# The last rotation of odd tiles on VectorE, and two steps of the exit moved forward

**Profiler page.** The page is one execution under the profiler, slowest core; times in us unless marked ns, Lnnn a source line. Parts: engine busy times, 40 slices in busy tenths (PEclk is TensorE's granted clock), DMA queues, the critical chain, the costliest instruction groups (busy, mean ns, idle before and its releaser), DMA issues.

```text
span 627.1 us, 12913 instructions
## 1 busy us (share of the span) xinstructions
PE 590.5 (94%) x4144; PEld 503.2 (80%) x4144; DVE 467.3 (75%) x815; ACT 372.1 (59%) x866; POOL 404.9 (65%) x404
## 2 busy tenths in 40 slices
PE   5999999999999989598999699899999999999997
PEld 5788888888888879598989588688888888888884
DVE  5599999999999887974557455475777777777773
ACT  4677777777777625385665676654444444444441
POOL 4577675767676744758567870086777777777940
PEclk9999999999999999698999899899999999999999
DMA  7111212121212005243323120017955556555401
GB/s 239 43 52 51 75 50 75 50 75 50 75 50 75 1 1 132 53 102 102 69 68 68 35 67 2 0 51 164 205 141 132 133 146 151 146 135 133 121 1 67
DMA packets 40526, 53.15 MB, mean 85 GB/s; under 512 B 7601, under 2 KB 29617, under 8 KB 40497
## 3 DMA queue, kind: packets, MB, share of 16 engines
q1 hardware_dynamic: 40496, 52.78, 32.5%
HBM read 43.06 MB, written 1.31 MB: 71 GB/s over the span
## 4 chain that ended last, share of the span: by engine, by line
PE 74%; POOL 12%; issue 7%; ACT 3%; DVE 2%; DMA 1%; SPq 0%; DVEq 0%; POOLq 0%
PE ps L1258 19%; PE ps L1260 18%; PE ps L1259 18%; POOL qkT L498 6%; PE ps L1323 5%; PE ps L1311 5%; POOL sw L494 5%; PE ps L1338 5%; PE ps L1468 1%; POOL resid L505 1%; PE ps L1479 1%; ACT probs L607 1%; POOL qkT L494 1%; DMA resid<-in_x 1%; PE ps L1530 0%
## 5 line engine op out<-in xcount | busy, mean ns | idle before, releaser
L509 POOL TENSOR_TENSOR w_hi<-w_raw,ones 128x256 fp32r<-128x256 f32 x80 | 76.0, 949 | 73.8 <-PE ps L1260 73.8
L1136 DVE TENSOR_TENSOR wqkv_lo<-tq,wqkv_hi 128x512 fp32r<-128x512 f32 x80 | 71.8, 935 | 62.1 <-ACT wqkv_hi L797 62.1
L797 ACT ACTIVATE wqkv_hi<-tq 128x512 fp32r<-128x512 f32 x80 | 46.6, 625 | 76.4 <-PE ps L1260 73.8
L511 POOL TENSOR_TENSOR w_lo<-w_raw,w_hi 128x256 fp32r<-128x256 f32 x80 | 84.3, 1054 | 6.3
L430 POOL TENSOR_TENSOR probs<-probs,rsum 128x512 f32<-128x512 f32 x32 | 49.4, 1545 | 53.2 <-DVE rsum L918 53.2
L1200 DVE TENSOR_TENSOR tq<-tq,cwb 128x512 f32<-128x512 f32 x64 | 71.9, 1161 | 0.8 <-ACT tq L788 0.6
L788 ACT ACTIVATE tq<-ps,hbias 128x512 f32<-128x512 f32 x72 | 49.6, 689 | 33.5 <-PE ps L1260 32.8
L902 DVE SCALAR_TENSOR_TENSOR cT_lo<-c_raw,nclT,cT_hi 128x256 fp32r<-128x256 f32 x64 | 65.6, 1063 | 1.2 <-ACT cT_hi L587 1.1
L1258 PE MATMUL ps<-xT_hi,w_hi 128*128 128x512 f32 x160 | 64.1, 401 | 1.9 <-ACT tq L788 1.0
L1260 PE MATMUL ps<-xT_hi,w_lo 128*128 128x512 f32 x160 | 64.0, 400 | 0.0
L1259 PE MATMUL ps<-xT_lo,w_hi 128*128 128x512 f32 x160 | 63.6, 398 | 0.0
(11 more groups left out here) (211 smaller groups left out, 1723.3 us busy)
## 6 DMA issues: line engine op xcount, KB each, us to landing
cwb<-cw_scratch SPq DMA_DIRECT2D x64, 256.0 KB, 3.9
c_raw<-in_keys_t SPq DMA_DIRECT2D x32, 256.0 KB, 2.6
w_raw<-in_L_ffn_w SPq DMA_DIRECT2D x64, 128.0 KB, 3.3
sw<-tq SPq DMA_DIRECT2D x56, 128.0 KB, 2.3
wraw<-in_L_attn_qkv_w SPq DMA_DIRECT2D x24, 128.0 KB, 2.4
w_raw<-in_L_ffn_sw SPq DMA_DIRECT2D x16, 128.0 KB, 2.5
resid<-in_x SPq DMA_DIRECT2D x2, 512.0 KB, 5.1
wraw<-in_L_attn_out_w SPq DMA_DIRECT2D x8, 128.0 KB, 2.6
```

The costliest lines, as they stand in the source:

```text
L509: nc.gpsimd.tensor_tensor(hi, raw, one, ALU.mult).then_inc(s["ffn_hi_ready"], 1)
L511: return nc.gpsimd.tensor_tensor(lo, raw, f32(hi), ALU.subtract)
L1136: nc.vector.tensor_tensor(h_lo[par][:, cols], hid[par][:, cols], f32(h_hi[par][:, cols]), ALU.subtract)\
```

**Old kernel.**

| | us |
|---|---|
| median of 3 runs | 627.2 (626.67 to 627.75) |
| profiled execution, its own time | 628.84 |
| its span in the profile | 627.1 |
| TensorE busy in the span | 590.5 (94%) |
| VectorE busy | 467.3 (75%) |
| ScalarE busy | 372.1 (59%) |
| GpSimd busy | 404.9 (65%) |

**Task.**

```python
x = x + xattn(layernorm(x), ctx)        # cross attention: 32 batches, 32 queries, 257 keys, 16 heads of 16
x = x + attn(layernorm(x))              # self attention with rotary positions, 16 heads of 64
x = x + ffn(layernorm(x))               # 2 shared MLPs and 64 routed experts, top 8

# in attn
def rot(t):                             # on q and k
    t0, t1 = t[..., 0], t[..., 1]
    r0 = t0 * cos - t1 * sin
    r1 = t1 * cos + t0 * sin
q, k = rot(q), rot(k)
attn = softmax(q @ k.T / 8)
x = x + (attn @ v) @ out_w + out_b
```

**Patch.** The set `DVE_PIECES` gains pieces 15, 23 and 31, the last pieces of tile steps 1, 3 and 5. GpSimd skips them, and VectorE rotates them at the end of its tile step, behind `add_out`. At the exit VectorE's `add_out(TT - 3, 0)` stands ahead of `stream3_lo(1)` instead of behind it, and TensorE's `hidden_half(1, 3, 0)`, with its two waits, ahead of `stream_t(4)` and `stream_t(5)`. The condition `not meanwhile` goes; no call of `tile_step` passes that argument.

```diff
--- before.py
+++ after.py
@@ -43,7 +43,7 @@
 SLOTS = 4
 PIECES = STEPS * HP
 XTB, OTB, VB, QB = 5, 2, 3, (6, 7, 0, 1)
-DVE_PIECES = (1, 3, 5, 7)
+DVE_PIECES = (1, 3, 5, 7, 15, 23, 31)
 LN_STEPS = 6
 EXP_SET, SILU_SET = "natural_log_exp_and_others", "silu_and_others"
 
@@ -532,7 +532,8 @@
             add_bias(1)
             for t in range(TT - 2):
                 for n in range(HP + 4 * t, HP + 4 * t + 4):
-                    rotate(n)
+                    if n not in DVE_PIECES:
+                        rotate(n)
                 if t + 2 < TT - 1:
                     add_bias(t + 2)
 
@@ -1069,8 +1070,10 @@
                 if t > 0:
                     mixed_lo(t - 1)
                 probabilities(t, (lambda: tile_lo((t + 3) // 2)) if t in (1, 3) else meanwhile)
-                if t > 0 and not meanwhile:
+                if t > 0:
                     add_out(t - 1)
+                if t % 2:
+                    rotate(HP + 4 * t + 3)
 
             dve.wait_ge(s["xb_ready"], 1)
 
@@ -1120,8 +1123,8 @@
             mixed_lo(TT - 3)
             probabilities(TT - 2)
             stream3_lo(0)
+            add_out(TT - 3, 0)
             stream3_lo(1)
-            add_out(TT - 3, 0)
             below_max(TT - 1)
             probabilities(TT - 1)
             mixed_lo(TT - 2)
@@ -1584,11 +1587,11 @@
             stream_t(3)
             pe.wait_ge(s["w2_ready"], 2)
             out_half(1, 1, 0).then_inc(s["y_half"], 1)
-            stream_t(4)
-            stream_t(5)
             pe.wait_ge(s["silu_done"], 2)
             pe.wait_ge(s["w1_ready"], 4)
             hidden_half(1, 3, 0)
+            stream_t(4)
+            stream_t(5)
             pe.wait_ge(s["x3T_ready"], len(X3))
             pe.wait_ge(s["x2_ready"], TT)
             hidden_half(0, 0, 1)
```

**Effect.** The edit saved 0.97% of the run time.

| | before | changed |
|---|---|---|
| median, us | 627.48 (625.32 to 628.53, 6 runs) | 621.19 (619.53 to 623.57, 6 runs) |
| ratio, 95% interval | | 0.9903 (0.9875 to 0.9931) |
| span of the profiled execution, us | 627.1 | 621.8 |

The kernel became 6.3 us faster, 1.0%. The profiled executions, of 628.84 and 623.57 us, are both at the long end of their kernel's runs, and their spans differ by 5.3 us. The page of the changed kernel: TensorE's low-clock slice at 282 to 298 us (an 8 before) is now a 9. Two low slices remain behind 258 us, where the head scores of tile 6 and the last transposes stand.

A forecast was written before the change was run, and what follows sets the result against it. TensorE was taken to bound the attention stage. Shorter waits (4.6 to 5.7 us), returned clock (0.5 to 2 us) and the exit (0.5 us, less 0 to 0.2) made 6.7 us together: 620.5 us, range 617.8 to 623.6.

The forecast's parts named there:

- The wait of 2.6 us at tile 2 nearly all goes: Head scores of tile 2: VectorE's rotation of piece 15 is ready by 286.5 to 287.5 us, removing nearly all 2.6 us.
- The 0.9 us at tile 4 goes: Head scores of tile 4, after tile step 3: the remaining wait of 0.9 us (3.5 less 2.6) disappears.
- Another 1.2 to 2.2 us at tile 6: Head scores of tile 6: piece 31 ready at 355.8 to 356.8 instead of 357.97 us, saving 1.2 to 2.2 us.
- The three waits together: TensorE's waits at the head scores of tiles 2, 4 and 6, 7.8 us before: 4.6 to 5.7 us saved.
- Shorter gaps may return 0.5 to 2 us of clock: Attention stage, slices at granted clock 0.8 with the first and last waits: shorter gaps may return 0.5 to 2 us.
- 0.5 us, less 0 to 0.2 us: Exit: expert 3's product moved into the 2.6 us wait saves 0.5 us; the addition moved forward loses 0 to 0.2 us.
- The feared opposite: VectorE's and GpSimd's rotations block each other, delaying the softmax 0.7 us in three tiles: 629.2 us; chance of slower 0.03.

**Why the total was right, and which terms were not.**

The main cause is as forecast: TensorE waited at the head scores of tiles 2, 4 and 6 for GpSimd's fourth rotation of a tile step, and with that rotation on VectorE it waits less. With the three rotations alone on VectorE and the exit untouched the kernel took 622.4 us against 627.7, 5.3 us less, where the whole change took 6.3 us off. With unused products in the waits, which keep the granted clock at its full 2.4 GHz at the head scores in both kernels, the changed kernel was still 5.0 us faster (620.1 against 625.2 us); in their traces it gained 4.2 us between the scores of tile 1 and tile 7. So the place of the rotations is the larger part of the gain, and the clock the smaller.

The forecast was 620.5 us in 617.8 to 623.6; measured 621.19. By its steps:

- **"The wait of 2.6 us at tile 2 nearly all goes": failed, too large.** 1.2 us of it stayed. The step assumed that VectorE's rotation takes 1.4 to 2.4 us; it took 3.2 us (284.55 to 287.73 us), because GpSimd was rotating piece 14 at the same time. VectorE's product of this size takes 0.69 us undisturbed, and 1.49 and 1.66 us here; GpSimd's addition took 1.62 instead of 1.27 us, while its product just before took 1.29 us. The Trainium skill, "GPSIMD Engine Reference", section "Key points", says that GpSimd shares its SBUF interfaces with VectorE and contends with VectorE instructions that have two inputs in SBUF; both instructions of a rotation are of this kind, and the trace agrees: VectorE's two instructions and GpSimd's addition are slowed while both rotate.
- **"The 0.9 us at tile 4 goes": right.** No wait is left there. VectorE's rotation ended at 319.23 us and the scores began at 319.55.
- **"Another 1.2 to 2.2 us at tile 6": just missed, and then in part given back.** The wait fell from 4.35 to 3.22 us, by 1.1 us; the rotation took 2.5 us, where 2.4 us were allowed. TensorE then ran longer at 1.2 GHz: the scores took 3.78 us as before, and the clock came back only at about 358.4 us, after several of the values' products. The lead, 5.82 us when the scores of tile 6 were read, was 5.14 us at those of tile 7.
- **The three waits together**: forecast 4.6 to 5.7 us, measured 1.4 + 0.9 + 1.1 = 3.4 us in the waits themselves.
- **"Shorter gaps may return 0.5 to 2 us of clock": right in size inside the stage.** From the scores of tile 1 to those of tile 7 TensorE took 95.81 us before and 91.23 us after, 4.6 us less, of which 3.4 us are the waits and 1.2 us what remains, mostly clock. At tile 2 the scores took 2.06 instead of 2.85 us and the products up to tile 3 gained 0.75 us more (a lead of 2.75 us grew to 3.50 us). At tile 6 no clock came back; 0.7 us of the lead was lost. With the rotation of piece 15 alone moved, 3.2 us were gained, of which the wait itself is 1.5 us (2.6 to 1.1).
- **The exit, "0.5 us, less 0 to 0.2 us": too large.** The moves themselves are worth 0.1 us. From the scores of tile 7 to nearly the end of the kernel the profiled executions took 244.6 us without the moves and 244.5 us with them where the clock fell at the exit (0.89 in 388 to 404 us), and 243.1 and 242.95 us where it stayed at 1.00. The product moved forward shortened the wait at the last transposes from 2.6 to 1.2 us, but 0.77 us of a new wait stand right behind them, and the addition moved forward cost 0.27 us (a wait of 1.16 instead of 0.89 us) where nothing to 0.2 us was allowed.
- **The clock at the exit was not counted.** It was worth 1.6 us in these traces. Both moves alone measured 2.0 us (0.4 to 2.8), and 20 unused products in the wait for the last transposes, with no product moved, 1.7 us (0.3 to 2.2); both had a mean granted clock of 0.988 against 0.984. What is beyond 0.1 us is not the order of the work; the clock and chance are what remain. That the moves or the fillers cause the higher clock is not shown: it stayed up in two profiled executions with the long wait unchanged, and it fell in that of the changed kernel all the same (0.79 in 390 to 398 us). The gains do not simply add: 5.3 us and 2.0 us alone, 6.3 us together.
- **The feared opposite** (both engines block each other, the rotation ends later than GpSimd's did and the softmax is delayed by 0.7 us in three tiles; put at 629.2 us, where its terms give 629.3) happened in its first step only. Both engines were slowed, but the rotation for tile 2 ended at 287.73 us instead of 289.70, and the one for tile 6 at 352.17 instead of 357.98 us. VectorE had nothing else to do there: it stood idle for 3.0 us behind the output row of tile step 1 before the change.

That the time came out so close is in part luck. The waits gave about 1.2 us less than the least forecast and the exit's order 0.2 to 0.4 us less, and what filled the gap was mostly clock beyond what the sum had counted: the changed kernel's six runs had a mean granted clock of 0.990, those of the kernel before 0.984. In the two profiled executions, where the clock fell at the exit in both, the spans differ by 5.3 us: 4.6 us in the attention stage, 0.1 us at the exit, and 0.6 us gained before the scores of tile 1, where nothing was changed.

**What to carry to other kernels.**

When a helper engine's serial chain ends last, handing one link to an engine that idles there pays even if both then slow each other. Cost the link at its contended duration, which was 1.5 to 2.3 times the undisturbed one here (2.1 to 3.2 us against 1.4). A wait of TensorE can cost more than its length: behind most of the waits of 2.6 to 4.7 us here the products ran at half clock for a while. So price a shortened wait with and without the clock, and look whether the clock is really kept. Before you credit a small gain to an edit, cut the traces of several kernels at the same two instructions on either side of it: here, of 2.0 us of difference in the times, the order of the work was worth 0.1 us.

**What the runs showed of the hardware.**

- The same wait did not always cost the clock. At tile 2 a wait of 2.59 us left the scores at 2.85 us, one of 2.79 us (the kernel with fillers at the exit) at 3.59 us, and one of 2.90 us (the kernel with the exit's moves alone) at 2.06 us. So the mean granted clock differs between executions of one kernel, 0.980 to 0.988 in the 21 runs of the kernel before on one chip, and slower runs have the lower clock: 629.35 to 629.91 us at 0.980, 625.18 and 625.25 us at 0.987 and 0.988. The changed kernel ran from 619.53 us at 0.992 to 623.57 us at 0.986.
- At the last transposes the clock did not follow the length of the wait either. With a wait of 2.6 us it was 0.89 over 388 to 404 us in two profiled executions and 1.00 in two others; with two waits of 1.18 and 0.77 us and 0.5 us of work between them it was 0.89 in two and 1.00 in one. Falling there cost 1.6 us (244.6 against 243.1 us between the same two instructions).
- The products that only kept TensorE at work held the clock at its full level behind the waits in which they stood. The Trainium skill, "TensorE: Matmul & The Clock Gate", section "What's actually happening", says that "the default state is throttled, and activity releases the throttle"; the filled kernels agree, with 2.06 us for the scores of tile 6 instead of 3.79 us.
- A shorter wait need not shorten the time at low clock. At tile 6 the clock was low until about 362.8 us before and about 358.4 us after (worked out from 0.62 in 362 to 363 us and 0.80 in 358 to 359 us); TensorE's work began 4.5 us before that point in the one and 5.9 us in the other, and so more of it ran at 1.2 GHz.
- Of VectorE and GpSimd, both working on 128x512 tiles in SBUF, VectorE lost more: 7.7 us for the six instructions of its rotations against 6 x 0.69 = 4.1 us, 3.6 us more. At tile 2 GpSimd's addition grew from 1.27 to 1.62 us and its bias addition from 0.73 to 1.17 us beside them, 0.8 us more, where VectorE's two grew by 1.8 us.
